# First-half operands and low-rank product moved into the output projection's block, gate/up tiles 0 and 1 side by side, layer 3's A by chunks

## The chip, the cores and the metric

One core of a Trainium2 chip runs the whole program. The metric is the device time of one execution in microseconds (us). The core has TensorE for matmuls (PE; PEld is its weight load), VectorE (DVE), ScalarE (ACT), GpSimd (POOL) and SyncE (SP), which issues most DMAs; POOL issues the indirect ones (gathers). Each engine runs its own list of instructions in order, and semaphores tie the lists together.

## The reference

1024 tokens (32 sequences of 32) of width 512 go through four residual layers. Layer 0 is attention over a paged cache and ends in a projection `Wo`. Layers 1 to 3, cut to what matters:

```python
def lora_add(base, inp, A, B):                      # A, B chosen per sequence
    t = jnp.einsum('bri,bni->bnr', A[idx], inp)     # rank 16
    return base + jnp.einsum('bor,bnr->bno', B[idx], t) * 0.5
gate = lora_add(x @ W_gate.T, x, A_gate, B_gate)    # 512 -> 1376
up   = lora_add(x @ W_up.T,   x, A_up,   B_up)
act  = jax.nn.silu(gate) * up
x = x + lora_add(act @ W_down.T, act, A_down, B_down)   # layer 1
x = x + einsum(einsum(x, B2[id2]), A2[id2])             # layer 2, rank 16, B first, then A
x = x + x @ W3.T + einsum(einsum(x, A3[id3]), B3) * 0.5 # layer 3, rank 32
```

All of it is computed to fp32 precision.

## The kernel before, in words

x is kept transposed in SBUF (`x_t`: 128 partitions, 4 chunks of 128 features, 1024 tokens). A large product in fp32 is made of three passes (`product3`, L113 to L123): both operands are split into a rounded part `_hi` (by ACT, a Copy) and the rest `_lo` (by DVE, a subtraction), and PE adds lo\*hi, hi\*hi and hi\*lo in one PSUM bank. Small products run on plain fp32 operands; each shows as two matmul records in the trace.

The program is a chain of blocks, one list for each engine; at a block's end every engine waits for all the others (L999 is the end of the output projection's block). Two blocks matter here.

`project_out` (L984 to L1090): eight steps k over the heads, for each the two halves h of the tokens; step k uses buffers k % 2. PSUM bank c \* 2 + h holds chunk c of half h. After the last step of a half, DVE adds that half's four banks to x (L1089). Meanwhile POOL gathers layer 1's low-rank tables, SP loads gate/up tiles 0 and 1 (L1122), and ACT arranges the tables (`arrange`, L1169).

`tail` (L1175 on): layers 1 to 3 for 512 tokens, twice: `body(0, True)` is the first half and a loop of one step the second. In order on PE: the low-rank product of gate and up (L1369); for each of 11 tiles f of 128 features `gate` (24 matmuls of 512 columns for gate and up into banks 4, 5 or 6, 7, then the rank part L1345, which needs the gathered `b_gu`) and `t_down` of the tile before (L1359, which needs that tile's activation from ACT L1487 and DVE L1573); `W_down` (11 steps k of 12 matmuls into banks 4 to 7); its rank part (L1390); layer 2's B (L1403) and A (L1411); layer 3's A (L1419, all 4 groups in one bank, started when DVE has added layer 2 to all four chunks), `W3`, layer 3's B (L1435).

At the start of the first half DVE clears two tables (L1600, L1601), then ACT and DVE split the half's x (L1475, L1555) and gate/up tiles 0 and 1 (L1457, L1542). SP loads b3, two tiles of `W_down` and then gate/up tile f once tile f - 2 has been split (L1247, L1122, L1267). POOL gathers four tables `b_gu`, and then layer 3's A.

Of the kernel before, what the change touches and what calls it, by code (L numbers as in the profile page):

```python
# [21 lines left out]
F32R = mybir.dt.float32r  # L22
# [5 lines left out]
P = 128  # L28
BANK = 512
# [96 lines left out]
def bank(ps, n, width=BANK):  # L126
    return ps[:, n * BANK:n * BANK + width]
# [856 lines left out]
def project_out(nc, sem, a, s, t, ps, wo, tf):  # L984


    with ExitStack() as ctx:
        sb = lambda name, shape, dt=F32: ctx.enter_context(nc.sbuf_tensor(name, shape, dt))
        w, o = wo["w"], wo["o"]
        w_hi = [sb(f"w_out_hi{n}", [P, REP, HID], F32R) for n in range(2)]  # L990
        w_lo = [sb(f"w_out_lo{n}", [P, REP, HID], F32R) for n in range(2)]
        o_hi = [sb(f"o_hi{n}", [P, REP, BATCH, SEQ], F32R) for n in range(2)]
        o_lo = [sb(f"o_lo{n}", [P, REP, BATCH, SEQ], F32R) for n in range(2)]
        hi_done, lo_done, used, added = sem("wo_hi"), sem("wo_lo"), sem("wo_used"), sem("wo_added")
        HALVES = TOK // BANK
        PER_K = HALVES * REP
        seqs = lambda h: slice(h * BATCH // HALVES, (h + 1) * BATCH // HALVES)

        with nc.Block() as block:  # L999
# [25 lines left out]
            @block.tensor  # L1025
            def _(pe):
                def body(it, first, last):
                    for n in range(2):
                        for h in range(HALVES):
                            for r in range(REP):  # L1030

                                pe.wait_ge(lo_done, (it * 2 + n) * PER_K + h * REP + r + 1)
                                for c in range(CH):
                                    cols = slice(c * P, c * P + P)
                                    mm = product3(nc, bank(ps, c * HALVES + h),
                                                  (w_hi[n][:, r, cols], w_lo[n][:, r, cols]),
                                                  (o_hi[n][:, r, seqs(h), :], o_lo[n][:, r, seqs(h), :]),
                                                  first and n == 0 and r == 0, last and n == 1 and r == REP - 1)
                            mm.then_inc(used, 1)

                body(0, True, False)
                with pe.Fori(1, HK // 2 - 1) as it:
                    body(it, False, False)
                body(HK // 2 - 1, False, True)

            @block.scalar
            def _(act):
# [18 lines left out]
                for k in range(GU_STEPS):  # L1066
                    arrange(nc, act, tf, 0, k)

            @block.vector
            def _(dve):  # L1070
# [31 lines left out]
def tail_first(nc, sem, ctx):  # L1102
# [72 lines left out]
def tail(nc, sem, a, s, t, ps, tf):  # L1175
# [4 lines left out]
    with ExitStack() as ctx:  # L1180
        sb = lambda name, shape, dt=F32: ctx.enter_context(nc.sbuf_tensor(name, shape, dt))
        DN_N = FCH + CH
        w_gu = tf["w"]
        w_hi = [sb(f"w_gu_hi{n}", [P, 2, CH, P], F32R) for n in range(2)]
        w_lo = [sb(f"w_gu_lo{n}", [P, 2, CH, P], F32R) for n in range(2)]
        w_dn = [sb(f"w_dn{n}", [P, HID]) for n in range(2)]
# [9 lines left out]

        x_hi, x_lo = sb("x_half_hi", [P, CH, HALF], F32R), sb("x_half_lo", [P, CH, HALF], F32R)
        gated = [sb(f"gated{n}", [P, HALF]) for n in range(2)]
# [9 lines left out]
        b_gu_in, b_dn_in, a2_in, b3_in = sem("b_gu_in"), sem("b_dn_in"), sem("a2_in"), sem("b3_in")  # L1208
        w_hi_done, w_lo_done, w_used = sem("w_gu_hi"), sem("w_gu_lo"), sem("w_gu_used")
        dn_in = [sem(f"w_dn_in{n}") for n in range(2)]  # L1210
        dn_hi_done, dn_lo_done, dn_used = sem("w_dn_hi"), sem("w_dn_lo"), sem("w_dn_used")
        x_hi_done, x_lo_done, x3_hi_done, x3_lo_done = sem("xh_hi"), sem("xh_lo"), sem("x3_hi"), sem("x3_lo")
        t_mm, t_done, t_dn_mm = sem("t_mm"), sem("t_done"), sem("t_dn_mm")
        cleared = sem("t_cleared")
# [22 lines left out]
        with nc.Block() as block:  # L1237
# [76 lines left out]
            def _(pe):  # L1314
                def t_bank(h, first, k):

                    if not first or k >= 2:
                        pe.wait_ge(t_done, h * T_N + max(k - 1, 0))
                    return bank(ps, 2 + k % 2)

                def x_at(h, c, lo, width):
                    return t["x"][:, c, bass.ds(h * HALF + lo, width)]

                def gate(h, first, f):
# [13 lines left out]
                    last.then_inc(w_used, 1)  # L1338
                    if f == 0:
                        pe.wait_ge(b_gu_in, (h + 1) * GPH2 * 16)  # L1340
                        pe.wait_ge(t_done, h * T_N + T_GU + 1)
# [8 lines left out]
                def t_down(h, first, f):  # L1350
# [11 lines left out]
                    mm.then_inc(t_dn_mm, 1)  # L1362

                def body(h, first):
                    dst = t_bank(h, first, T_GU)
                    for g in range(GPH2):
                        pe.wait_ge(arranged, h * AR_N + done_after("a_gu", 2 * CH, g))
                        for c in range(CH):
                            last = nc.tensor.matmul(dst[:, g * GTOK2:g * GTOK2 + GTOK2], gu_t[g][:, c, :],  # L1369
                                                    x_at(h, c, g * GTOK2, GTOK2), start=(c == 0), stop=(c == CH - 1))  # L1370
                    last.then_inc(t_mm, 1)
                    for f in range(FCH):
# [5 lines left out]
                    for k in range(FCH):  # L1378
                        pe.wait_ge(dn_lo_done, h * DN_N + k + 1)
                        pe.wait_ge(hid_lo_done, h * FCH + k + 1)  # L1380
                        for c in range(CH):
                            cols = slice(c * P, c * P + P)
                            last = product3(nc, bank(ps, 4 + c), (dn_hi[k % 2][:, cols], dn_lo[k % 2][:, cols]),
                                            (hid_hi[:, k, :], hid_lo[:, k, :]), k == 0, False)
                        last.then_inc(dn_used, 1)
                    pe.wait_ge(b_dn_in, (h + 1) * GPH * 16)
# [20 lines left out]
                    pe.wait_ge(a2_in, (h + 1) * GPH * 16)  # L1407
                    pe.wait_ge(t_done, h * T_N + T_2 + GPH)
                    for c in range(CH):
# [3 lines left out]
                        last.then_inc(acc_mm, 1)  # L1413

                    pe.wait_ge(added, h * A_N + A_3)
                    dst = t_bank(h, first, T_3)
                    for g in range(GPH3):
                        for c in range(CH):
                            last = nc.tensor.matmul(dst[:, g * GTOK3:g * GTOK3 + GTOK3], a3_t[g][:, c, :],  # L1419
                                                    x_at(h, c, g * GTOK3, GTOK3), start=(c == 0), stop=(c == CH - 1))  # L1420
# [23 lines left out]
            def _(act):  # L1444
# [22 lines left out]
                def body(h, first):  # L1467
# [43 lines left out]
            def _(dve):  # L1511
# [52 lines left out]
                def body(h, first):  # L1564
                    rest_x(h, x_lo, x_hi, x_hi_done, x_lo_done)
                    for f in range(2):
                        rest_gate(h, f)
# [25 lines left out]
                    own(h, T_3, t_3[:, :, :], bank(ps, 2 + T_3 % 2).rearrange("p (g x) -> p g x", g=GPH3), LORA_SCALE,  # L1593
                        mask4.unsqueeze(1).to_broadcast([P, GPH3, GTOK3]))
# [92 lines left out]
```

## Time and profile before

| | |
|---|---|
| median of 3 runs | 1478.27 us (1472.33, 1478.27, 1479.79) |
| the profiled execution's own time | 1475.98 us |
| its span in the profile | 1474.2 us |
| busy in the span: PE, PEld, DVE, ACT, POOL | 95%, 85%, 70%, 62%, 57% |
| output projection's block | about 989 to 1171.6 us |
| tail, first half; second half | 1171.6 to 1325; 1325 to 1474 us |

The page cuts the span into 40 slices: PE is at 8 or 9 tenths in nearly all, DVE and ACT fall to 2 to 4 tenths in the tail. So in the tail a microsecond counts where PE stands still or runs at the lower clock, and the views to read are PE's waits, its timeline, and the stretches with their granted clock.

### The profile page before, as it was taken

Reading aid. Unit: us, or ns where it says so; the run is one execution under the profiler, and the core shown is the slowest. Engines: PE = TensorE matmul, PEld = TensorE weight load, DVE = VectorE, ACT = ScalarE, POOL = GpSimd, SP = SyncE. Lnnn points to the kernel's source line nnn. Section 1 sums busy time; section 2 is a strip of 40 time slices with the busy share of each in tenths; the row PEclk is TensorE's granted clock in tenths of the full one; section 3 lists DMA queues with packets and bytes.
Section 4 is the critical chain, followed back from the end, with each engine's and each line's share of the span. In section 5 each row is a group of like instructions: output and inputs, shape, how many; then the busy total and the mean of one; then the engine's idle time right before and its main releaser. Section 6 shows DMA issues by size and latency. Waiting matters only on the chain. (4 is left out here: it accounts for less than half of the span.)

```text
span 1474.2 us, 32045 instructions
## 1 busy us (share of the span) xinstructions
PE 1407.5 (95%) x9304; PEld 1251.7 (85%) x9304; DVE 1026.8 (70%) x2344; ACT 915.4 (62%) x2166; POOL 839.4 (57%) x1127
## 2 busy tenths in 40 slices
PE   6999999998999999999999999989999989999998
PEld 4878888878999999999999999978888767777776
DVE  8999999618999999989999998974323323243324
ACT  5878888737888888878888887864323123232321
POOL 6556565547777778777787877837000145553500
PEclk9999999999999999999999999999999999999999
DMA  5223234387889888888888897949340143354321
GB/s 169 87 86 143 114 120 165 105 301 234 274 280 292 275 278 274 280 278 276 272 274 279 283 293 245 302 163 352 129 171 0 52 150 114 84 192 135 101 58 50
DMA packets 194528, 284.96 MB, mean 193 GB/s; under 512 B 17441, under 2 KB 153377, under 8 KB 188962
## 3 DMA queue, kind: packets, MB, share of 16 engines
q1 hardware_dynamic: 163490, 184.27, 38.3%
q0 software_dynamic: 30976, 99.90, 19.9%
q8 instruction: 34, 0.56, 0.2%
q14 instruction: 28, 0.23, 0.0%
HBM read 240.06 MB, written 44.04 MB: 193 GB/s over the span
## 5 line engine op out<-in xcount | busy, mean ns | idle before, releaser
L850 PE MATMUL ps<-probs_t,v_pages 128*128 128x128 f32 x2048 | 272.1, 276 | 4.3 <-ACT probs_new_t L887 2.4
L901 ACT ACTIVATE probs<-probs,low 128x544 f32<-128x544 f32 x256 | 192.1, 750 | 106.2 <-DVE low L945 105.9
L850 PEld LDWEIGHTS ps<-probs_t,v_pages 128*128 128x128 f32 x2048 | 249.8, 192 | 8.2 <-ACT probs_new_t L887 2.7
L938 DVE TENSOR_TENSOR k_lo<-k_pages,k_hi 128x576 fp32r<-128x576 f32 x256 | 199.1, 778 | 44.6 <-ACT k_hi L878 44.6
L121 PE MATMUL ps<-k_hi,q_lo 128*128 128x272 f32 x512 | 171.2, 334 | 21.2 <-issue 12.0
L945 DVE CUSTOM_DVE_ANT_0 probs<-ps,mask 128x544 f32<-128x544 f32 x256 | 183.0, 715 | 0.0
L878 ACT ACTIVATE k_hi<-k_pages 128x576 fp32r<-128x576 f32 x256 | 170.6, 668 | 5.7 <-DMA k_pages<-in_k_pages 4.8
L932 DVE TENSOR_SCALAR probs<-probs,inv 128x544 f32<-128x544 f32 x256 | 146.8, 573 | 38.2 <-PE ps L123 4.5
L121 PE MATMUL ps<-w_qkv_hi,x_lo 128*128 128x512 f32 x384 | 160.0, 417 | 11.3 <-POOL w_qkv_lo L606 9.8
L223 POOL DMA_INDIRECT v_pages<-in_v_rows,v_rows_now x128 | 129.3, 1010 | 58.7 <-issue 30.3
L210 POOL DMA_INDIRECT k_pages<-in_k_pages,k_rows_now x128 | 130.6, 1020 | 55.2 <-issue 27.2
L622 POOL TENSOR_TENSOR turned<-m 128x512 f32<-128x512 f32 x80 | 103.1, 1289 | 101.2 <-ACT normed L461 65.5
L886 ACT ACTIVATE probs_t<-ps 128x512 f32<-128x512 f32 x256 | 148.9, 582 | 17.8 <-PE ps L838 17.7
L835 PE MATMUL ps<-consts,probs 128*128 128x128 f32 x1024 | 154.1, 273 | 0.6 <-DVE probs L932 0.6
L787 POOL TENSOR_TENSOR q_lo<-q,q_hi 128x128 fp32r<-128x128 f32 x256 | 141.4, 553 | 20.5
L123 PE MATMUL ps<-w_qkv_lo,x_hi 128*128 128x512 f32 x384 | 152.2, 396 | 0.0
L122 PE MATMUL ps<-w_qkv_hi,x_hi 128*128 128x512 f32 x384 | 151.3, 394 | 0.0
L123 PE MATMUL ps<-k_lo,q_hi 128*128 128x272 f32 x512 | 149.6, 292 | 0.0
L122 PE MATMUL ps<-k_hi,q_hi 128*128 128x272 f32 x512 | 149.4, 292 | 0.0
L835 PEld LDWEIGHTS ps<-consts,probs 128*128 128x128 f32 x1024 | 122.9, 141 | 1.0 <-DVE probs L932 1.0
L785 POOL CAST q_hi<-q 128x128 fp32r<-128x128 f32 x256 | 108.0, 422 | 25.1 <-POOLq L302 11.9
L121 PEld LDWEIGHTS ps<-k_hi,q_lo 128*128 128x128 f32 x512 | 97.7, 191 | 27.2 <-issue 18.7
(138 smaller groups left out, 3265.9 us busy)
## 6 DMA issues: line engine op xcount, KB each, us to landing
k_pages<-in_k_pages SPq DMA_DIRECT2D x384, 128.0 KB
q_scratch<-k_pages SPq DMA_DIRECT2D x8, 2048.0 KB, 7.3
q<-q_scratch SPq DMA_DIRECT2D x32, 512.0 KB
o_scratch<-o_t SPq DMA_DIRECT2D x32, 512.0 KB
o_in<-o_scratch SPq DMA_DIRECT2D x16, 1024.0 KB, 8.7
w_qkv<-in_w_qkv SPq DMA_DIRECT2D x11, 1024.0 KB, 8.8
w_gu<-in_w_gu SPq DMA_DIRECT2D x22, 512.0 KB, 3.5
k_pages<-k_scratch SPq DMA_DIRECT2D x64, 128.0 KB
```

What stands on the lines that cost most here:

```text
L121: nc.tensor.matmul(dst, ll, rh, start=start, stop=False)
L122: nc.tensor.matmul(dst, lh, rh, start=False, stop=False)
L123: return nc.tensor.matmul(dst, lh, rl, start=False, stop=stop)
L787: nc.gpsimd.tensor_tensor(q_lo[slot][:, :], q[n][:, h, :], q_hi[slot][:, :], ALU.subtract)\
L835: nc.tensor.transpose(ps[:, (4 + b) * BANK + c * P:(4 + b) * BANK + c * P + P], src[:, CHUNK[c]:CHUNK[c] + P], ident)
L850: nc.tensor.matmul(dst, vg[n][:, c, h * D:h * D + D], pt[b][:, c, :], start=(c == 0), stop=False)
L878: nc.scalar.activation(k_hi[j % RING][:, :, :], kg[n][:, :, h, :], ACT.Copy).then_inc(k_hi_done, 1)
L886: nc.scalar.activation(pt[b][:, :, :].rearrange("p c x -> p (c x)"), bank(ps, 4 + b), ACT.Copy)
L901: nc.scalar.activation(p[:, :], p[:, :], ACT.Exp, bias=low[b][:, 0:1], scale=-1.0, accum_out=tot[b][:, :]).then_inc(exp_done, 1)
L932: nc.vector.tensor_scalar(p[:, :], p[:, :], inv[j % 2][:, 0:1], None, ALU.mult).then_inc(prob_done, 1)
L938: nc.vector.tensor_tensor(k_lo[j % RING][:, :, :], kg[n][:, :, h, :], k_hi[j % RING][:, :, :], ALU.subtract)\
L945: nc.vector.tensor_tensor_reduce(out=pr[j % PROBS][:, :].rearrange("p (g x) -> p g x", g=2), in0=score_banks(j), in1=mask[j // HK][:, :].r ...
```

## The change

1. The rounded and rest parts of the first half's x, and of gate/up tile 0, are made in `project_out`'s block: ACT after DVE's additions of half 0, DVE between its additions of half 0 and half 1. They lie in the space of `o_hi0` and `w_out_hi0` (buffers 0 are last read in step 6).
2. The first half's low-rank product of gate and up is issued by PE at the end of that block, behind its last projection matmul.
3. In the first half, `gate` and its rank part are two functions. The matmuls of tiles 0 and 1 come first, then the rank parts of 0 and 1, then tile 2, its rank part, and `t_down` of 0 and 1.
4. In both halves the first step of `W_down` for output chunks 2 and 3 comes ahead of the last `t_down`.
5. In both halves layer 2's A goes group by group (each after its own half of the middle product), and layer 3's A goes chunk by chunk, into four banks in place of one.

```diff
+    x_half, w_gate = first_half(tf)          # project_out
...
     body(HK // 2 - 1, False, True)           # PE
+    pe.wait_ge(added, CH)
+    low_rank_gate(nc, pe, t, ps, tf, 0, 0)
...
     for k in range(GU_STEPS):                # ACT
         arrange(nc, act, tf, 0, k)
+    for c in range(CH):
+        act.wait_ge(added, c + 1)
+        nc.scalar.activation(x_half[0][:, c, :], t["x"][:, c, 0:HALF], ACT.Copy).then_inc(tf["x_hi_done"], 1)
+    act.wait_ge(tf["w_in"][0], 16)
+    nc.scalar.activation(w_gate[0], tf["w"][0][:, :, :, :], ACT.Copy).then_inc(tf["w_hi_done"], 1)
...
     for h in range(HALVES):                  # DVE
+        if h == 1:
+            for c in range(CH):
+                dve.wait_ge(tf["x_hi_done"], c + 1)
+                nc.vector.tensor_tensor(x_half[1][:, c, :], t["x"][:, c, 0:HALF], x_half[0][:, c, :], ...
+            dve.wait_ge(tf["w_hi_done"], 1)
+            nc.vector.tensor_tensor(w_gate[1], tf["w"][0][:, :, :, :], w_gate[0], ALU.subtract)...
         dve.wait_ge(used, (HK - 1) * HALVES + h + 1)
...
+def low_rank_gate(nc, pe, t, ps, tf, h, at):
+    dst = bank(ps, 2)
+    for g in range(GPH2):
+        pe.wait_ge(tf["arranged"], h * len(ARRANGE) + 2 * g + 2)
+        for c in range(CH):
+            last = nc.tensor.matmul(dst[:, g * GTOK2:g * GTOK2 + GTOK2], tf["gu_t"][g][:, c, :],
+                                    t["x"][:, c, bass.ds(at + g * GTOK2, GTOK2)], start=(c == 0), stop=(c == CH - 1))
+    last.then_inc(tf["t_mm"], 1)
...
                 def body(h, first):          # tail, PE
+                    if first:
+                        gate(h, first, 0)
+                        gate(h, first, 1)
+                        gate_rank(h, 0)
+                        gate_rank(h, 1)
+                    else:
+                        pe.wait_ge(t_done, h * T_N)
+                        low_rank_gate(nc, pe, t, ps, tf, h, h * HALF)
+                    for f in range(2 if first else 0, FCH):
                         gate(h, first, f)
+                        gate_rank(h, f)
+                        if first and f == 2:
+                            t_down(h, first, 0)
                         if f >= 1:
                             t_down(h, first, f - 1)
+                    down(h, 0, (2, 3))
                     t_down(h, first, FCH - 1)
+                    down(h, 0, (0, 1)).then_inc(dn_used, 1)
+                    for k in range(1, FCH):
+                        down(h, k, range(CH)).then_inc(dn_used, 1)
...
-                    pe.wait_ge(t_done, h * T_N + T_2 + GPH)
-                    for c in range(CH):
-                        for g in range(GPH):
+                    for g in range(GPH):
+                        pe.wait_ge(t_done, h * T_N + T_2 + g + 1)
+                        for c in range(CH):
...
-                    pe.wait_ge(added, h * A_N + A_3)
+                    for c in range(CH):
+                        pe.wait_ge(added, h * A_N + A_2 + c + 1)
+                        for g in range(GPH3):
+                            last = nc.tensor.matmul(bank(ps, g, GTOK3), a3_t[g][:, c, :], ...
...
-                    for f in range(2):       # ACT and DVE of the tail, first half
+                    for f in range(1 if first else 0, 2):
```

PE at the end of the output projection, before. L123 is the last projection matmul, `gu_t0` to `gu_t3` are the arranged tables of the low-rank product, L999 and L1313 are the two branches around the block's end, L121 is gate/up tile 0:

```order
L123 MATMUL ps<-o_lo1,w_out_hi1 128x512
L999 UNCONDITIONAL_BRANCH
L1313 UNCONDITIONAL_BRANCH [waits barrier_Pool_Activation_PE_DVE_SP_release]
L1369 MATMUL ps<-x_t,gu_t0 128x128 [waits arranged]
L1369 MATMUL ps<-x_t,gu_t0 128x128 x3
L1369 MATMUL ps<-x_t,gu_t1 128x128 [waits arranged]
L1369 MATMUL ps<-x_t,gu_t1 128x128 x3
L1369 MATMUL ps<-x_t,gu_t2 128x128 [waits arranged]
L1369 MATMUL ps<-x_t,gu_t2 128x128 x3
L1369 MATMUL ps<-x_t,gu_t3 128x128 [waits arranged]
L1369 MATMUL ps<-x_t,gu_t3 128x128 x3
L121 MATMUL ps<-x_half_hi,w_gu_lo0 128x512 [waits xh_lo,w_gu_lo]
```

and now (L1158 is the low-rank product, L1000 and L1357 the branches; `x_space` and `w_space` hold the x parts and tile 0):

```order
L123 MATMUL ps<-o_lo1,w_out_hi1 128x512
L1158 MATMUL ps<-x_t,gu_t0 128x128 [waits arranged,wo_added]
L1158 MATMUL ps<-x_t,gu_t0 128x128 x3
L1158 MATMUL ps<-x_t,gu_t1 128x128 [waits arranged]
L1158 MATMUL ps<-x_t,gu_t1 128x128 x3
L1158 MATMUL ps<-x_t,gu_t2 128x128 [waits arranged]
L1158 MATMUL ps<-x_t,gu_t2 128x128 x3
L1158 MATMUL ps<-x_t,gu_t3 128x128 [waits arranged]
L1158 MATMUL ps<-x_t,gu_t3 128x128 x3
L1000 UNCONDITIONAL_BRANCH
L1357 UNCONDITIONAL_BRANCH [waits barrier_Pool_Activation_PE_DVE_SP_release]
L121 MATMUL ps<-x_space,w_space 128x512 [waits xh_lo,w_gu_lo]
```

The 16 products of `gu_t` stand ahead of the block's end instead of behind it, and tile 0 is what PE does first behind it.

DVE at the same place, before (L1089 adds the banks of half 0, then of half 1; L1600 clears a table of the tail):

```order
L1089 TENSOR_TENSOR x_t<-x_t,ps 128x512 [waits wo_used]
L1089 TENSOR_TENSOR x_t<-x_t,ps 128x512 x3
L1089 TENSOR_TENSOR x_t<-x_t,ps 128x512 [waits wo_used]
L1089 TENSOR_TENSOR x_t<-x_t,ps 128x512 x3
L999 UNCONDITIONAL_BRANCH
L1510 UNCONDITIONAL_BRANCH [waits barrier_Pool_Activation_PE_DVE_SP_release]
L1600 MEMSET t_dn0 128x256
```

and now (L1106 adds, L1098 makes the x parts, L1101 tile 0's rest):

```order
L1106 TENSOR_TENSOR x_t<-x_t,ps 128x512 [waits wo_used]
L1106 TENSOR_TENSOR x_t<-x_t,ps 128x512 x3
L1098 TENSOR_TENSOR x_space<-x_t,x_space 128x512 [waits xh_hi] x4
L1101 TENSOR_TENSOR w_space<-w_gu0,w_space 128x1024 [waits w_gu_hi]
L1106 TENSOR_TENSOR x_t<-x_t,ps 128x512 [waits wo_used]
L1106 TENSOR_TENSOR x_t<-x_t,ps 128x512 x3
L1000 UNCONDITIONAL_BRANCH
L1571 UNCONDITIONAL_BRANCH [waits barrier_Pool_Activation_PE_DVE_SP_release]
L1662 MEMSET t_dn0 128x256
```

The four subtractions of x and the one of tile 0 stand between the two groups of additions; before, they stood behind the clearing in the tail.

PE in layers 2 and 3, first half, before (`t_20`, `t_21` are the two groups of layer 2's middle product, `a2_0`, `a2_1` their tables, L1419 is layer 3's A with the tables in `gu_t0` to `gu_t3`):

```order
L1411 MATMUL ps<-t_20,a2_0 128x256 [waits t_done,a2_in]
L1411 MATMUL ps<-t_21,a2_1 128x256
L1411 MATMUL ps<-t_20,a2_0 128x256
L1411 MATMUL ps<-t_21,a2_1 128x256
L1411 MATMUL ps<-t_20,a2_0 128x256
L1411 MATMUL ps<-t_21,a2_1 128x256
L1411 MATMUL ps<-t_20,a2_0 128x256
L1411 MATMUL ps<-t_21,a2_1 128x256
L1419 MATMUL ps<-x_t,gu_t0 128x128 [waits t_done,acc_added]
L1419 MATMUL ps<-x_t,gu_t0 128x128 x3
L1419 MATMUL ps<-x_t,gu_t1 128x128 x4
```

and now (L1471 and L1480):

```order
L1471 MATMUL ps<-t_20,a2_0 128x256 [waits t_done,a2_in]
L1471 MATMUL ps<-t_20,a2_0 128x256 x3
L1471 MATMUL ps<-t_21,a2_1 128x256 [waits t_done]
L1471 MATMUL ps<-t_21,a2_1 128x256 x3
L1480 MATMUL ps<-x_t,gu_t0 128x128 [waits acc_added]
L1480 MATMUL ps<-x_t,gu_t1 128x128
L1480 MATMUL ps<-x_t,gu_t2 128x128
L1480 MATMUL ps<-x_t,gu_t3 128x128
L1480 MATMUL ps<-x_t,gu_t0 128x128 [waits acc_added]
L1480 MATMUL ps<-x_t,gu_t1 128x128
```

The wait for both groups became one for each, and the wait for all four chunks of x before layer 3's A became one for each chunk of four products.

## Rows read from the trace of the kernel before

**Rows 1.** PE's waits in total: line waited for, us in total, times, longest us.

```profile
PE ps L1345 <- DMA b_gu<-in_b_gu,tail_rows_now: 4.8, 1, 4.8
...
PE ps L1411 <- DVE t L1524: 2.2, 2, 1.1
...
PE ps L1359 <- DVE gated L1573: 1.7, 2, 0.8
PE ps L1419 <- DVE x_t L1562: 1.6, 2, 0.8
```

**Rows 2.** PE's timeline, start of the tail: start, us busy, engine, line, work [idle before].

```profile
1168.44 0.39 PE L123 MATMUL ps<-o_lo,w_out_hi 128*128 128x512 f32 x1
1171.67 5.38 PE L1369 MATMUL ps<-x_t,gu_t 128*128 128x128 f32 x32 [2.84 <-PEq L999]
...
1187.30 2.08 PE L1345 MATMUL ps<-t_gu,b_gu 64*128 64x128 f32 x16 [4.76 <-DMA b_gu<-in_b_gu,tail_rows_now]
...
1203.63 1.16 PE L1345 MATMUL ps<-t_gu,b_gu 64*128 64x128 f32 x16
1204.72 0.66 PE L1359 MATMUL ps<-gated,dn_t 128*64 128x128 f32 x8
```

**Rows 3.** The chain of waits, one undisturbed tile of the first half: start, us, work.

```profile
1218.42 1.09 PE ps L1345 x16
1219.51 0.59 PE ps L1359 x8
...
1225.78 1.09 PE ps L1345 x16
```

**Rows 4.** Stretches: length, busy by engine, PE's granted clock, DMA share, GB/s.

```profile
1172.00:1174.00 2.00, 2.00 (x11) 2.00 (x11) 1.95 (x6) 2.00 (x5) 1.33 (x2) 0.50 0.53 177
1174.00:1176.00 2.00, 2.00 (x16) 2.00 (x15) 2.00 (x4) 2.00 (x3) 1.70 (x2) 0.76 0.92 268
...
1192.00:1194.00 2.00, 2.00 (x10) 1.61 (x9) 0.83 (x2) 0.01 (x1) 1.70 (x2) 0.99 0.32 84
```

**Rows 5.** PE's timeline, the same low-rank product in the second half.

```profile
1325.06 3.73 PE L1369 MATMUL ps<-x_t,gu_t 128*128 128x128 f32 x32
```

**Rows 6.** DVE's timeline from the last projection step to gate/up tile 2.

```profile
1157.99 2.48 DVE L1089 TENSOR_TENSOR x_t<-x_t,ps 128x512 f32<-128x512 f32 x4 [24.14 <-PE ps L123]
1168.87 2.48 DVE L1089 TENSOR_TENSOR x_t<-x_t,ps 128x512 f32<-128x512 f32 x4 [8.40 <-PE ps L123]
...
1172.89 2.50 DVE L1555 TENSOR_TENSOR x_half_lo<-x_t,x_half_hi 128x512 fp32r<-128x512 f32 x4
...
1191.00 1.23 DVE L1542 TENSOR_TENSOR w_gu_lo<-w_gu,w_gu_hi 128x1024 fp32r<-128x1024 f32 x1 [0.26 <-ACT w_gu_hi L1457]
```

**Rows 7.** ACT's timeline, start of the tail.

```profile
1171.65 2.19 ACT L1475 ACTIVATE x_half_hi<-x_t 128x512 fp32r<-128x512 f32 x4 [37.48 <-PEq L999]
1173.74 1.99 ACT L1457 ACTIVATE w_gu_hi<-w_gu 128x1024 fp32r<-128x1024 f32 x2
```

**Rows 8.** DMA issues at 1176.4 to 1177.2 us: work, KB, us to landing.

```profile
w_gu<-in_w_gu SPq DMA_DIRECT2D x1, 512.0 KB, 8.6
b_gu<-in_b_gu,tail_rows_now POOLq DMA_INDIRECT x1, 10.7
```

**Rows 9.** The same at 1177.2 to 1179 us.

```profile
w_gu<-in_w_gu SPq DMA_DIRECT2D x1, 512.0 KB, 10.1
```

**Rows 10.** Timeline, PE at the last tile's activation, first half.

```profile
1265.09 0.66 PE L1359 MATMUL ps<-gated,dn_t 128*64 128x128 f32 x8 [0.83 <-DVE gated L1573]
```

**Rows 11.** PE's timeline, layers 2 and 3, first half.

```profile
1302.55 3.69 PE L1411 MATMUL ps<-t,a 128*128 128x256 f32 x16 [1.11 <-DVE t L1524]
1307.02 3.84 PE L1419 MATMUL ps<-x_t,gu_t 128*128 128x128 f32 x32 [0.78 <-DVE x_t L1562]
```

**Rows 12.** DVE's timeline there.

```profile
1301.20 1.21 DVE L1524 SCALAR_TENSOR_TENSOR t<-ps,consts 64x128 f32<-64x128 f32 x4
1303.69 0.69 DVE L1562 TENSOR_TENSOR x_t<-x_t,ps 128x512 f32<-128x512 f32 x1 [1.28 <-PE ps L1411]
```

More of the change, by code:

```diff
@@ L1116, in tail_first, with first_half @@
         "idx_done": sem("tail_idx"), "gather_go": sem("tail_gather_go"),
-    }
+        "x_space": sb("x_space", [P, REP, BATCH, SEQ], F32R),
+        "w_space": sb("w_space", [P, REP, HID], F32R),
+        "x_hi_done": sem("xh_hi"), "x_lo_done": sem("xh_lo"),
+        "w_hi_done": sem("w_gu_hi"), "w_lo_done": sem("w_gu_lo"), "t_mm": sem("t_mm"),
+    }
+def first_half(tf):
+    flat = tf["x_space"][:, :, :, :].rearrange("p r b s -> p (r b s)")
+    x = [flat[:, n * CH * HALF:(n + 1) * CH * HALF].rearrange("p (c x) -> p c x", c=CH) for n in range(2)]
+    flat = tf["w_space"][:, :, :].rearrange("p r e -> p (r e)")
+    size = 2 * CH * P
+    w = [flat[:, n * size:(n + 1) * size].rearrange("p (m c x) -> p m c x", m=2, c=CH) for n in range(2)]
+    return x, w
+def low_rank_gate(nc, pe, t, ps, tf, h, at):
[6 more added lines that the diff above has]
+    last.then_inc(tf["t_mm"], 1)
 def load_gate(sp, a, tf, f):
@@ L1183, in tail @@
         w_gu = tf["w"]
-        w_hi = [sb(f"w_gu_hi{n}", [P, 2, CH, P], F32R) for n in range(2)]
-        w_lo = [sb(f"w_gu_lo{n}", [P, 2, CH, P], F32R) for n in range(2)]
+        (x_hi, x_lo), (w_hi0, w_lo0) = first_half(tf)
+        w_hi = [w_hi0, sb("w_gu_hi1", [P, 2, CH, P], F32R)]
+        w_lo = [w_lo0, sb("w_gu_lo1", [P, 2, CH, P], F32R)]
         w_dn = [sb(f"w_dn{n}", [P, HID]) for n in range(2)]
@@ L1338, in gate, with gate_rank @@
                     last.then_inc(w_used, 1)
+                def gate_rank(h, f):
                     if f == 0:
@@ L1362, in t_down, with down @@
                     mm.then_inc(t_dn_mm, 1)
-                def body(h, first):
-                    dst = t_bank(h, first, T_GU)
-                    for g in range(GPH2):
-                        pe.wait_ge(arranged, h * AR_N + done_after("a_gu", 2 * CH, g))
-                        for c in range(CH):
[L1369 to L1372, printed above, removed]
+                def down(h, k, chunks):
+                    pe.wait_ge(dn_lo_done, h * DN_N + k + 1)
+                    pe.wait_ge(hid_lo_done, h * FCH + k + 1)
+                    for c in chunks:
+                        cols = slice(c * P, c * P + P)
+                        last = product3(nc, bank(ps, 4 + c), (dn_hi[k % 2][:, cols], dn_lo[k % 2][:, cols]),
+                                        (hid_hi[:, k, :], hid_lo[:, k, :]), k == 0, False)
+                    return last
@@ L1407, in body @@
                     pe.wait_ge(a2_in, (h + 1) * GPH * 16)
-                    pe.wait_ge(t_done, h * T_N + T_2 + GPH)
-                    for c in range(CH):
-                        for g in range(GPH):
+                    for g in range(GPH):
+                        pe.wait_ge(t_done, h * T_N + T_2 + g + 1)
+                        for c in range(CH):
                             last = nc.tensor.matmul(bank(ps, 4 + c)[:, g * GTOK:g * GTOK + GTOK],
                                                     a2[g][:, c * P:c * P + P], t_2[g][:, :], start=True, stop=True)
-                        last.then_inc(acc_mm, 1)
-                    pe.wait_ge(added, h * A_N + A_3)
[L1416 to L1419, printed above, removed]
+                            if g == GPH - 1:
+                                last.then_inc(acc_mm, 1)
+                    for c in range(CH):
+                        pe.wait_ge(added, h * A_N + A_2 + c + 1)
+                        for g in range(GPH3):
+                            last = nc.tensor.matmul(bank(ps, g, GTOK3), a3_t[g][:, c, :],
                                                     x_at(h, c, g * GTOK3, GTOK3), start=(c == 0), stop=(c == CH - 1))
@@ L1473, in body @@
                         place(h, k)
-                    for c in range(CH):
+                    for c in range(0 if not first else CH, CH):
                         nc.scalar.activation(x_hi[:, c, :], t["x"][:, c, bass.ds(h * HALF, HALF)], ACT.Copy)\
                           .then_inc(x_hi_done, 1)
-                    for f in range(2):
+                    for f in range(1 if first else 0, 2):
                         split_gate(h, first, f)
@@ L1564, in body @@
                 def body(h, first):
-                    rest_x(h, x_lo, x_hi, x_hi_done, x_lo_done)
-                    for f in range(2):
+                    if not first:
+                        rest_x(h, x_lo, x_hi, x_hi_done, x_lo_done)
+                    for f in range(1 if first else 0, 2):
                         rest_gate(h, f)
```

26 lines of the change are left out of this document (11 added, 15 removed).

## The prediction

> **What bounds the kernel now.** The page comes first: PE is busy 95% of the span, and in the tail DVE and ACT are busy a fifth to four tenths, so the tail's time is PE's, plus what PE loses. The list of PE's waits says where it loses: 4.8 us once before the rank part of gate/up tile 0, for the gathered tables, and, twice each (once in each half), about 1.1 us before layer 2's A, 0.83 us before the last `t_down` and 0.78 us before layer 3's A [rows 1, 10, 11]. PE's timeline at the start of the tail shows one more, 2.84 us at the block's end [rows 2]. The view of stretches adds what no wait shows: after such a wait PE works at half its clock. The granted clock is 0.50 (1.2 GHz) from 1172 to 1174, and full again (2.4 GHz) at about 1175.0, since 0.76 over 1174 to 1176 is half a stretch at each level [rows 4]. The low-rank product takes 5.38 us there and 3.73 in the second half [rows 2, 5]; tile 0's rank part takes 2.08 against 1.16 [rows 2].
>
> **Start of the first half.** The gathers pin it, so I count from L = 1187.30, when the tables are there and the first rank part starts [rows 2]. Before, tile 3 starts when `t_down` of tile 1 is through, at 1204.72 + 0.59 = 1205.31, which is L + 18.0 [rows 2, 3].
>
> After the change PE goes on from its last projection matmul, which starts at 1168.44, into the low-rank product without a pause: at the upper level 3.73 us, to 1172.4 [rows 2, 5]. The release of the block took 0.32 us before (DVE's last addition ended at 1168.87 + 2.48 = 1171.35, PE began at 1171.67) [rows 2, 6]; PE now comes last there, and with the same release the tail begins at 1172.7, 1.05 us later than before. One tile's 24 matmuls take 1225.78 - 1219.51 - 0.59 = 5.68 us [rows 3], so tile 0 ends at 1178.4 and tile 1 at 1184.1. Tile 1 does not wait: its rounding is half of 1.99 us and its rest 1.23 us behind four short clearings, all done by about 1175.5 [rows 6, 7].
>
> Then PE stands again for the tables, until L'. How L' stands to L is shown by no row, so it is bounded. POOL issues its gathers 1.05 us later, and by that alone L' = L + 1.05. Against that, the DMA engines were only 0.53 busy in 1172 to 1174 [rows 4], and SP asks for tiles 2 and 3 now at about 1174 and 1175 and not at 1176.6 and after 1177.2: the same bytes start earlier in relation to the block, which fills that gap; the low end is L - 0.5. The high end is the shift and what tile 3 takes ahead of the last gather. Tile 2 landed 8.6 us after its issue (about 1185.2), the last gather 10.7 after its own (1187.3), tile 3 10.1 after an issue past 1177.2, so at 1187.3 or up to 1 us later [rows 8, 9]: all three ended together, and at most about 1 us of tile 3 can move ahead. High end L + 2.0. I take L + 0.8, nearest to the plain shift.
>
> The Trainium skill, "DMA: Bandwidth & Descriptors", section "Queues, rings and completion order", says that each DMA engine takes turns, packet by packet, between the queues that have work for it. That speaks against this change: SP's tiles, asked for earlier, would take every second turn from the gathers from the start. By it alone L' would be near L + 1.5, and the sum below 0.7 us smaller. That a 512 KB tile took 8.6 and 10.1 us beside the gathers [rows 8, 9] agrees with turns being shared.
>
> From L' on: two rank parts at half clock, about 2.0 us each, to L' + 4.0. Tile 2 then needs its rest, which hangs on the first rank part through ACT (activation, then the rounding of tile 2) and DVE; it ended at 1191.00 + 1.23, L + 4.93 [rows 6], so tile 2 starts at L' + 5.0, after a wait of 1 us that the tile 1 matmuls used to hide. Then 5.68 for tile 2, 1.09 for its rank part, 2 x 0.59 for `t_down` of 0 and 1 [rows 3]: tile 3 starts at L' + 12.95. That is 18.0 - 12.95 = 5.06 us less, less the shift of L'.
>
> The clock can take some of it. After the restart at 1171.67 the upper level was back in 3.3 us, after that at 1187.30 in 4.7 (0.99 over 1192 to 1194) [rows 2, 4]. Either would fall within the two rank parts here, before tile 2. But the 1 us wait comes in between, and no row shows a restart with such a gap. Bounds: nothing, or tile 2 wholly at the lower level, 5.68 x 0.85 = 4.8 us (0.85 from 2.08 against about 1.1). I take 0.3, near the low end, as both restarts came back in time. Sum of this part: 5.06 - 0.8 - 0.3 = 4.0 us; bounds -1.7 and 5.6.
>
> **The moved splits.** DVE's additions of half 0 end at 1157.99 + 2.48 = 1160.5; four x rests 2.50 and one tile's rest 1.23 end at 1164.2; the additions of half 1 are due at 1168.87 [rows 6]. ACT's four roundings (2.19) and half of 1.99 fit in its 37 us of idle time [rows 7]. Cost nothing, with a cover of 4.6 us; past that, every microsecond would be one on the path. What they leave free in the tail is already in the times above.
>
> **The first step of `W_down` ahead of the last `t_down`.** Six matmuls, 6 x 5.68 / 24 = 1.4 us, stand where PE waited 0.83 us for the last activation [rows 3, 10]. Their inputs belong to tile 0 and are long made, and their banks 6 and 7 belong to tile 9. I take 0.7 a half (0.83 less a little for the two extra changes of product; bounds 0.4 and 0.83): 1.4 us.
>
> **Layers 2 and 3.** DVE makes the middle product in four operations, 1.21 us from 1301.20 [rows 12]; the first group is ready after two, at 1301.8, and PE started at 1302.55, 0.14 after the last [rows 11]. So PE starts 0.6 earlier, and the second group is there before the first one's four products (1.8 us) are through. The price of the new order: chunk 0 is complete after 5 of 8 products and not after 2, 2.3 us after the start, at 1304.25; DVE began 0.2 us after that before [rows 12], adds four chunks in 2.48 [rows 6] and ends at 1307.0, as before. Layer 3's A, chunk by chunk in 3.84 us, starts when layer 2's A ends, at 1305.65; its last chunk is wanted at 1308.5 and is there. So its 0.78 us wait goes too [rows 11], and it ends at 1309.5, 1.4 us earlier. `W3` next needs DVE's rest of chunk 0, at 1307.6: not late. Two halves: 2.8 us; bounds 1.2 (only the first wait) and 3.8 (both waits whole, 1.11 + 0.78).
>
> **Sum.** 4.0 + 1.4 + 2.8 = 8.2 us, against the profiled execution's 1475.98 (span 1474.2, 1.8 around it): 1467.8. The median of the three runs is 2.3 us above that execution, and from it the sum gives 1470.1. I take the middle, 1469.
>
> **Rivals.**
> *The tables and the clock take the gain back.* L' at L + 1.5 to 2, and half of tile 2 at the lower level: the first part gives 5.06 - 1.7 - 2.4 = 1 us, the whole 5.2, the time 1472. For it: the wait is not removed but met again by 3.2 to 5 us of standing, after which half clock is certain, and the gap before tile 2 is new. Against it: the DMA engines have the same bytes to move, and both restarts recovered within 4.7 us.
> *All of it works.* L' at L, no clock cost, 0.83 and 1.6 a half: 5.06 + 1.66 + 3.2 = 9.9 us, 1467. For it: the DMA gap at 1172; against: POOL cannot start before the block ends.
> *Slower: the lower level stays.* PE meets tile 2 after 4 us of small products and a gap; if the upper level is not given back then, each tile costs 4.8 us more. The gain of 8.2 is gone after 1.7 tiles and the time 0.5% longer after 3.3; four tiles give 1469 + 19 = 1488. Against it: from tile 2 on PE has no gap, and dense matmuls brought the clock back each time.
> *The change does not do it.* DVE is not through with x and tile 0 when the last projection ends, and the tail starts late by what is missing; with 4.6 us eaten and 4 more, the first part is gone: 1473 to 1477. Against it: every operand is there 4 us before.
>
> **How the numbers follow.** Forecast 0.58, give-back 0.26, all of it 0.09, slower 0.05, not done 0.02. About 0.5%, 7.4 us, is what a measurement of this kernel can tell from no change. The forecast's own 7 to 9.5 us lies mostly above that (0.8 of 0.58), the third case wholly: faster 0.55. The rest of the forecast, give-back and not done: same 0.39. Slower 0.06, with a little for what I do not see. The range takes the bounds of the first part on one side (gain 3, from the higher median) and the best case on the other, with the spread of the runs: 1462.5 to 1476.
>
> **What would show it.** Low-rank product at 1168.7 for 3.7 us at full clock; first tile matmul at 1172.7; first rank part at 1188.1 after 4 us of waiting; tile 2 at 1193, tile 3 at 1201; no wait of PE on the activation before the last `t_down`; layer 3's A without a wait, 1.4 us after less time in each half. It is wrong if the tables come after 1189.3, if the lower clock reaches into tile 3, or if a wait on DVE appears at the block's end or before layer 3's A.

## The result, and the profile after

The changed kernel takes 1466.84 us (median of 13 runs, 1463.80 to 1474.69), the kernel before 1475.85 us (13 runs). The ratio is 0.9936, with a 95% interval of 0.9919 to 0.9952: 0.64% faster, about 9.4 us. The forecast was 1469.0 us.

The page of the changed kernel's profiled execution (1469.24 us), its span and its busy times by engine:

```profile
span 1467.4 us, 32046 instructions
...
PE 1410.2 (96%) x9304; PEld 1255.5 (86%) x9304; DVE 1029.0 (70%) x2344; ACT 911.0 (62%) x2166; POOL 833.8 (57%) x1127
```

In this execution the last projection matmul starts at 1170.46 and not at 1168.44 [rows 2]. Of these 2.02 us, 1.88 are there already at the first matmul of the projection (993.70 and 991.82), behind blocks that the change does not touch. So all times below are counted from P, the start of the last projection matmul. From P to the end of the span it was 305.76 us before and is 296.94 now: 8.82 us less.

PE's waits from there on (line waited for, us in total, times, longest us):

```profile
PE ps L1392 <- DMA b_gu<-in_b_gu,tail_rows_now: 4.6, 1, 4.6
PE ps L121 <- DVE w_space L1603: 2.0, 2, 1.2
PE ps L1471 <- DVE t L1585: 1.0, 2, 0.5
PE ps L121 <- PEq L1000: 0.5, 1, 0.5
```

Against [rows 1], the waits ahead of the last `t_down` (now L1406) and of layer 3's A (L1480) are gone, that of layer 2's A (L1471) is 0.5 us a half and not 1.1, and the block's end costs 0.5 us and not 2.84 [rows 2]. The wait for the tables stands at nearly its old length, 4.6 against 4.8. A wait of 1.2 us for tile 2's rest (L1603) is new; the other 0.8 us of that row, at the second half's first tile, were there before.

PE's timeline from the block's end to tile 3's rank part:

```profile
1170.46 0.40 PE L123 MATMUL ps<-o_lo,w_out_hi 128*128 128x512 f32 x1
1170.69 3.74 PE L1158 MATMUL ps<-x_t,gu_t 128*128 128x128 f32 x32
1174.90 0.47 PE L121 MATMUL ps<-x_space,w_space 128*128 128x512 f32 x1 [0.47 <-PEq L1000]
...
1190.62 3.69 PE L1392 MATMUL ps<-t_gu,b_gu 64*128 64x128 f32 x32 [4.59 <-DMA b_gu<-in_b_gu,tail_rows_now]
...
1195.51 0.50 PE L121 MATMUL ps<-x_space,w_space 128*128 128x512 f32 x1 [1.20 <-DVE w_space L1603]
...
1201.19 1.16 PE L1392 MATMUL ps<-t_gu,b_gu 64*128 64x128 f32 x16
1202.29 1.09 PE L1406 MATMUL ps<-gated,dn_t 128*64 128x128 f32 x16
...
1208.98 1.16 PE L1392 MATMUL ps<-t_gu,b_gu 64*128 64x128 f32 x16
```

The low-rank product costs 3.74 us at full clock where it cost 5.38 [rows 2]. The tables come at P + 20.16; before it was P + 18.86. The mark for the start as a whole is tile 3's rank part, called "rank 3" from here on: 1208.98 is P + 38.52, and before it was 1210.99 - 1168.44 = P + 42.55. The start gave 4.03 us. The rows of the kernel before, tile 0's first matmul and rank 3:

```profile
1176.81 0.47 PE L121 MATMUL ps<-x_half_hi,w_gu_lo 128*128 128x512 f32 x1
...
1210.99 1.16 PE L1345 MATMUL ps<-t_gu,b_gu 64*128 64x128 f32 x16
```

The stretches there (length, busy by engine, PE's granted clock, DMA share, GB/s):

```profile
1188.00:1190.00 2.00, 0.00 (x0) 0.00 (x0) 0.00 (x0) 0.00 (x0) 1.40 (x2) 1.00 0.94 348
1190.00:1192.00 2.00, 1.38 (x14) 1.38 (x16) 0.00 (x0) 0.00 (x0) 1.43 (x2) 0.69 0.43 117
1192.00:1194.00 2.00, 2.00 (x22) 2.00 (x20) 0.69 (x1) 1.34 (x2) 1.66 (x2) 0.50 0.19 66
1194.00:1196.00 2.00, 0.80 (x6) 0.48 (x5) 1.77 (x3) 2.00 (x5) 1.70 (x2) 0.96 0.12 33
```

While PE stands the granted clock still reads 1.00. It falls at about 1190.8, just after PE has gone on (0.69 over two us: 0.76 at the upper level, 1.24 at the lower), and is back at about 1194.2, before tile 2. The lower level so covers just the two rank parts.

PE's timeline in layers 2 and 3, first half:

```profile
1299.23 3.69 PE L1471 MATMUL ps<-t,a 128*128 128x256 f32 x16 [0.48 <-DVE t L1585]
1302.76 3.73 PE L1480 MATMUL ps<-x_t,gu_t 128*128 128x128 f32 x32
1306.25 0.48 PE L121 MATMUL ps<-hidden_hi,w_dn_lo 128*128 128x512 f32 x1
```

Here [rows 11] answer: from layer 2's A to layer 3's A it is 3.53 us and was 4.47.

The gain by place: 4.03 in the start, 0.68 and 0.72 at the last `t_down` (rank part of tile 10 to `W_down`'s rank part, 33.23 to 32.55 in the first half, 33.26 to 32.54 in the second), 1.69 and 1.66 in layers 2 and 3: 8.78 of the 8.82 us.

### The profile page after: what moved, and what is told of

Its sections match the earlier page's. It is cut to its first block and busy times, and to the rows that moved or that the text cites. A ratio compares the mean times of both kernels' runs of the same rounds, so it can differ in the third digit from the quotient of the medians.

```text
span 1467.4 us, 32046 instructions
## 1 busy us (share of the span) xinstructions
PE 1410.2 (96%) x9304; PEld 1255.5 (86%) x9304; DVE 1029.0 (70%) x2344; ACT 911.0 (62%) x2166; POOL 833.8 (57%) x1127
## 5 line engine op out<-in xcount | busy, mean ns | idle before, releaser
L121 PE MATMUL ps<-k_hi,q_lo 128*128 128x272 f32 x512 | 172.1, 336 | 16.2 <-DVE k_lo L938 7.8
L121 PE MATMUL ps<-w_qkv_hi,x_lo 128*128 128x512 f32 x384 | 160.3, 417 | 9.7 <-POOL w_qkv_lo L606 8.3
L123 PE MATMUL ps<-w_qkv_lo,x_hi 128*128 128x512 f32 x384 | 152.4, 397 | 0.0
L123 PE MATMUL ps<-k_lo,q_hi 128*128 128x272 f32 x512 | 150.6, 294 | 0.0
L787 POOL TENSOR_TENSOR q_lo<-q,q_hi 128x128 fp32r<-128x128 f32 x256 | 136.5, 533 | 20.5
L785 POOL CAST q_hi<-q 128x128 fp32r<-128x128 f32 x256 | 112.6, 440 | 26.7 <-POOLq L302 11.6
L121 PEld LDWEIGHTS ps<-k_hi,q_lo 128*128 128x128 f32 x512 | 98.6, 193 | 22.1 <-issue 13.5
```

The costliest lines, as they stand in the source:

```text
L121: nc.tensor.matmul(dst, ll, rh, start=start, stop=False)
L123: return nc.tensor.matmul(dst, lh, rl, start=False, stop=stop)
L787: nc.gpsimd.tensor_tensor(q_lo[slot][:, :], q[n][:, h, :], q_hi[slot][:, :], ALU.subtract)\
```

## The experiments

The theory behind the forecast, called the pin theory in the expectations: the start hangs on the gathered tables, which POOL asks for only behind the block's end. It follows, though the prediction does not say so, that moving operands ahead does nothing by itself; the time comes from work that PE finds to do before the tables are there. Its rivals: the operands and the early low-rank product give the gain by themselves; or SP's earlier tile loads slow the gathers.

**The ends alone.** Parts 1 to 3 are undone.

```diff
-                pe.wait_ge(added, CH)
-                low_rank_gate(nc, pe, t, ps, tf, 0, 0)
...
-                        gate(h, first, 0)
-                        gate(h, first, 1)
-                        gate_rank(h, 0)
-                        gate_rank(h, 1)
```

> Only the two changes at the end of each half stay (first step of W_down ahead of the last t_down; layer 2's A by groups and layer 3's A by chunks); the start of the first half is as before. Times are counted from P, the start of the last projection matmul. Pin theory (the first half's start hangs on the arrival of the gathered tables): tile 3 starts where it did before, P + 36.9, and what is left is the ends' 0.7 and 1.7 us a half: 4.8 us less than before. Rival (the operands made early are the gain, the ends only move waits about): under 2 us.

Ratio 0.9966 (0.9952 to 0.9980), about 5.0 us. Its waits of PE (L1375 is the rank part, L1141 the low-rank product, L1445 layer 2's A):

```profile
PE ps L1375 <- DMA b_gu<-in_b_gu,tail_rows_now: 5.0, 1, 5.0
PE ps L1141 <- PEq L999: 2.8, 1, 2.8
PE ps L1445 <- DVE t L1559: 1.0, 2, 0.5
```

Those of the start are as before, those of the last `t_down` and of layer 3's A are gone. Rank 3 stands at 1211.53 - 1168.73 = P + 42.80, near where it was. So parts 4 and 5 give their 5 us without the rest.

**The start alone.** Parts 4 and 5 are undone.

```diff
-                    down(h, 0, (2, 3))
                     t_down(h, first, FCH - 1)
-                    down(h, 0, (0, 1)).then_inc(dn_used, 1)
+                    down(h, 0, range(CH)).then_inc(dn_used, 1)
...
-                        pe.wait_ge(t_done, h * T_N + T_2 + g + 1)
+                    pe.wait_ge(t_done, h * T_N + T_2 + GPH)
...
-                        pe.wait_ge(added, h * A_N + A_2 + c + 1)
+                    pe.wait_ge(added, h * A_N + A_3)
```

> Only the changes at the start of the first half stay; both ends of the halves are as before. Pin theory: tables at P + 20.2, tile 3 at P + 32.8, 4.0 us less than before, and the waits of 0.83, 1.1 and 0.78 us back in each half. Rival: nearly the whole 9 us.

Ratio 0.9974 (0.9956 to 0.9992), about 3.8 us; rank 3 at 1209.92 - 1170.91 = P + 39.01, 3.54 us earlier than before. Its waits ahead of the last `t_down`, layer 2's A and layer 3's A are those of [rows 1] again (1.7, 2.2 and 1.6 us in total). The two sets add up: 5.0 + 3.8 against about 9.4 for both.

**Operands early, tiles not side by side.** The rank part of each tile follows its tile again; the rest of the change stays.

```diff
-                    if first:
-                        gate(h, first, 0)
-                        gate(h, first, 1)
-                        gate_rank(h, 0)
-                        gate_rank(h, 1)
...
-                    for f in range(2 if first else 0, FCH):
+                    for f in range(FCH):
```

> As the changed kernel, but in the first half tile 0's rank part stands again right behind tile 0's matmuls, then tile 1, its rank part, and so on. Pin theory: PE comes to the tables earlier and only waits longer, about 10 us; tables at P + 20.2, tile 3 18.0 us after them as before, at P + 38.2, which is 1.3 us later than in the kernel before; with the ends 3.5 us less than before in all. Rival (what the early operands take off PE's path, 2.4 us of standing and 1.7 us of half clock, is kept): tile 3 at P + 33, 8.5 to 9 us less in all.

Ratio 0.9976 (0.9956 to 0.9995), about 3.5 us; parts 4 and 5 alone gave 5.0. Its first rank part:

```profile
1191.51 2.08 PE L1392 MATMUL ps<-t_gu,b_gu 64*128 64x128 f32 x16 [10.11 <-DMA b_gu<-in_b_gu,tail_rows_now]
```

PE is ready for the tables at 1191.51 - 10.11 = 1181.40, P + 10.13, where it was P + 14.10 [rows 2]: 4.0 us earlier. The tables come at P + 20.24, 1.4 us later, and PE stands 10.11 us for them, where it stood 4.76. Rank 3 is at 1214.51 - 1171.27 = P + 43.24, 0.7 us later than before (1.3 were expected). Operands made early gain nothing by themselves, which rules out that rival.

**Tiles side by side, operands late.** Parts 1 and 2 are undone.

```diff
-                pe.wait_ge(added, CH)
-                low_rank_gate(nc, pe, t, ps, tf, 0, 0)
...
                     if first:
+                        low_rank_gate(nc, pe, t, ps, tf, 0, 0)
                         gate(h, first, 0)
                         gate(h, first, 1)
```

> As the changed kernel, but the x parts, tile 0's parts and the low-rank product are made at the start of the tail, as before; tiles 0 and 1 still stand side by side ahead of their rank parts. Pin theory: tile 0 from P + 8.4, tile 1 ends at P + 19.7, after the tables (P + 18.9), so PE does not wait for them and its clock does not fall; it waits 1.7 us for tile 2's rest; tile 3 at P + 31.6, 1.2 us earlier than in the changed kernel; 10 us less than before in all. Rival: the start gives nothing without the early operands: tile 3 at P + 36, under 6 us in all.

Ratio 0.9940 (0.9922 to 0.9958), about 8.9 us, which can't be told from the whole change; rank 3 at 1208.80 - 1170.22 = P + 38.58 against 38.52. The new order of the rank parts alone carries the gain of the start. PE's timeline at the first rank parts and at tile 2:

```profile
1189.66 2.06 PE L1375 MATMUL ps<-t_gu,b_gu 64*128 64x128 f32 x32
...
1193.73 0.74 PE L121 MATMUL ps<-x_space,w_space 128*128 128x512 f32 x1 [2.01 <-DVE w_space L1586]
...
1201.01 1.16 PE L1375 MATMUL ps<-t_gu,b_gu 64*128 64x128 f32 x16
...
1208.80 1.16 PE L1375 MATMUL ps<-t_gu,b_gu 64*128 64x128 f32 x16
```

The tables are waited for no more, the rank parts run at full clock (2.06 us against 3.69), and tile 2 starts at P + 23.5, 1.5 us earlier than in the changed kernel. The expected 10 us were missed for what comes then: tile 2 takes 1201.01 - 1193.73 = 7.28 us and not 5.68. The granted clock of the stretches says why:

```profile
1193.00:1194.00 1.00, 0.27 (x1) 0.27 (x2) 1.00 (x2) 1.00 (x3) 0.91 (x1) 0.91 0.23 66
1194.00:1195.00 1.00, 1.00 (x3) 0.81 (x3) 0.95 (x3) 1.00 (x2) 0.69 (x2) 0.50 0.53 86
...
1197.00:1198.00 1.00, 1.00 (x6) 0.77 (x5) 0.00 (x0) 0.00 (x0) 0.71 (x1) 0.88 0.82 184
```

After a stop of only 2.01 us the clock falls 0.1 us after the first matmul of tile 2 has started and comes back at about 1197.2. The price is 7.28 - 5.68 = 1.6 us, the same as on the changed kernel's rank parts (3.69 - 2.06). So rank 3 is where the whole change has it because two effects of one size meet: tile 2 starts 1.5 us earlier and takes 1.6 us longer.

**SP's tiles behind the tables.** SP asks for tile 2 only when the four tables are there.

```diff
                         if not first or f >= 2:
                             sp.wait_ge(w_lo_done, h * FCH + max(f - 1, 0))
+                            if first and f == 2:
+                                sp.wait_ge(b_gu_in, GPH2 * 16)
                             load_gate(sp, a, tf, f)
```

> As the changed kernel, but SP asks for gate/up tile 2 (and so for tile 3 behind it) only when the four tables are there. If SP's loads take turns from the gathers, the tables come up to 2.4 us earlier (1 MB at about 420 GB/s), at P + 18 to 19. If the gathers are paced by POOL's issue and their own rows, the tables stay at P + 20.2. The tiles come late here, so the whole time says nothing of this.

One run, 1466.53 us. PE's timeline:

```profile
1185.31 2.06 PE L1394 MATMUL ps<-t_gu,b_gu 64*128 64x128 f32 x32 [2.06 <-DMA b_gu<-in_b_gu,tail_rows_now]
...
1191.20 0.56 PE L121 MATMUL ps<-x_space,w_space 128*128 128x512 f32 x1 [3.84 <-DVE w_space L1605]
```

The tables come at 1185.31 - 1167.67, P + 17.64: 2.5 us earlier than in the changed kernel. The last gather lands 8.5 us after its issue and not 11.0. So SP's loads do hold the gathers up. The rank parts also run at full clock now (2.06 us). All of it is paid back at tile 2, which is late itself (3.84 us of waiting) and takes 1198.45 - 1191.20 = 7.25 us, as the clock falls behind this stop too. Rank 3 stands at 1206.23 - 1167.67 = P + 38.56, as without this edit.

**Tables gathered in the projection's block.** If arrival of the tables pins the start, an earlier gather is the remedy. POOL asks for them in `project_out`, once the splits of step 6 are made, into buffers 0 (`o_in0`, `w_out0`), which nothing reads after that, and one of their own. The two buffers are kept through the tail, and its small tiles `t_dn`, `t_2` and `t_3` move into them too, so rows of the tail now name `o_in`.

```diff
+                pool.wait_ge(lo_done, (HK - 1) * PER_K)
+                for g in range(GPH2):
+                    gather(nc, pool, a, tf, tf["b_gu"][g][:, :], "b_gu", I_NOW_G + g, tf["b_gu_in"])
...
+        "b_gu": [o0[:, 0:FPAD], o0[:, FPAD:2 * FPAD], w0[:, 0:FPAD], sb("b_gu3", [P, FPAD])], "b_gu_in": sem("b_gu_in"),
...
-                    for g in range(GPH2):
+                    for g in range(GPH2 if first else 0, GPH2):
```

> As the changed kernel, but POOL gathers the first half's four tables in the output projection's block, once step 6's operands are split (into the two input buffers that are free from there on, and one of its own). Pin theory: no wait for the tables, no half clock; tile 1 ends at P + 15.6, both rank parts at P + 17.8, then 1.8 us of waiting for tile 2's rest; tile 3 at P + 27.5, 5.3 us less than the changed kernel, 14 us less than the kernel before. Rival (SP's and POOL's transfers collide in the projection's block, or the tail's start has another limit close behind): under 2 us less than the changed kernel.

Ratio 0.9921 (0.9895 to 0.9947), about 11.6 us (4 runs). No wait for tables is left and rank 3 comes at 1201.60 - 1166.96 = P + 34.64, 3.9 us earlier than in the changed kernel, where 5.3 were expected. The miss is that of the fourth experiment: the pair of rank parts is followed by a stop of 2.01 us, and tile 2 takes 7.28 us. PE's timeline there:

```profile
1186.53 0.50 PE L121 MATMUL ps<-x_space,w_space 128*128 128x512 f32 x1 [2.01 <-DVE w_space L1610]
...
1193.81 0.72 PE L1399 MATMUL ps<-t_gu,o_in 64*128 64x128 f32 x8
```

And a stretch in tile 2, with a granted clock of 0.50:

```profile
1188.00:1189.00 1.00, 1.00 (x4) 0.81 (x3) 1.00 (x2) 0.73 (x2) 0.69 (x2) 0.50 0.87 336
```

**The same, and the old order.** With the tables there, nothing is left for tiles side by side to hide, and the stop is their price. The edit is the loop of the third experiment on top of the last one.

> As the one with early tables, but each rank part right behind its tile, as in the kernel before. Pin theory: with the tables there, nothing is gained by putting two tiles side by side, and the wait for tile 2's rest goes: tile 3 at P + 25.9, 6.9 us less than the changed kernel, 15.8 us less than the kernel before. Rival (side by side is better in itself): slower than with the tiles side by side.

Ratio 0.9894 (0.9873 to 0.9915), about 15.6 us; median 1459.73 us in 6 runs. PE's timeline at the projection's begin, at the tail's begin and at tile 3's rank part:

```profile
992.16 0.80 PE L121 MATMUL ps<-x_space,w_out_lo 128*128 128x512 f32 x1 [3.76 <-DVE o_lo L1091]
...
1173.22 0.47 PE L121 MATMUL ps<-x_space,w_space 128*128 128x512 f32 x1 [0.47 <-PEq L1001]
...
1200.32 0.71 PE L1399 MATMUL ps<-t_gu,o_in 64*128 64x128 f32 x8
```

PE's waits, from the last projection matmul to the end (L1469 is layer 2's A; the 0.8 us stand at the second half's first tile):

```profile
PE ps L1469 <- DVE o_in L1583: 1.0, 2, 0.5
PE ps L121 <- DVE w_space L1601: 0.8, 1, 0.8
PE ps L121 <- PEq L1001: 0.5, 1, 0.5
```

The start as one stretch:

```profile
1168.00:1200.00 32.00, 31.53 (x197) 25.82 (x196) 13.00 (x19) 11.04 (x16) 16.42 (x16) 1.00 0.44 140
```

PE is busy for 31.53 of 32 us at full clock, and rank 3 comes at 1200.32 - 1168.78, P + 31.54: 11.0 us earlier than before. PE waits for nothing between the block's end and rank 3, so what parts 1 and 2 save ahead of it, which gave nothing with late tables, should now count: tile 0 starts at P + 4.44, before it was 1176.81 - 1168.44 = P + 8.37. This is argued, as the early tables without these parts were not tried. The gathers cost nothing where they stand now: from the projection's first matmul to P it is 1168.78 - 992.16 = 176.62 us, and 1168.44 - 991.82 = 176.62 before. Against tiles side by side, rank 3 is 3.1 us earlier, and the six runs (1456.58 to 1461.56 us) all lie below the four of the sixth experiment (1461.59 to 1464.20). This kernel's interval lies below that of the changed kernel; the two were not timed side by side.

## Why the prediction came out as it did

The time, 1466.84 for 1469.0, was close and the side right. The time is the weaker test of it, as 1469.0 is the middle of two starting points, a median of three runs and one execution. The gain was 8.2 us by the forecast's sum, 8.82 in the two profiles and about 9.4 in the runs. By its own steps, counted from P:

- *Block's end.* Low-rank product 3.74 us at full clock, as forecast. The release took 0.47 us and not 0.32, so the tail begins 1.21 us later than before and not 1.05.
- *Cover of the moved splits.* DVE has 4.86 us idle between tile 0's rest and the additions of half 1, 4.6 were forecast; it costs nothing:

```profile
1164.81 1.22 DVE L1101 TENSOR_TENSOR w_space<-w_gu,w_space 128x1024 fp32r<-128x1024 f32 x1
...
1170.89 2.48 DVE L1106 TENSOR_TENSOR x_t<-x_t,ps 128x512 f32<-128x512 f32 x4 [4.86 <-PE ps L123]
```

- *The tables.* This step was off: L' - L is 1.30 and not 0.8. The plain shift was right: POOL issues the last gather at P + 9.09 and not P + 8.11, 0.98 us later (1.05 forecast). It lands after 11.0 us, where it took 10.7 [rows 8]; the first experiment, with the start as before, had 11.0 too, so these 0.3 us are no more than executions differ by. The last gather before:

```profile
1176.55 1.96 POOL L1142 DMA_INDIRECT b_gu<-in_b_gu,tail_rows_now  x1 [0.30 <-issue]
```

  and now, with the times to landing of the four:

```profile
1179.55 0.94 POOL L1185 DMA_INDIRECT b_gu<-in_b_gu,tail_rows_now  x1 [0.30 <-issue]
...
DMA to landing us min/median/max: 8.5/10.3/11.0
```

  The 0.25 us that the prediction took off, because SP's loads would fill a gap in DMA's work, did not come. SP asks for tile 2 at P + 5.6, as forecast, but DMA's share in the three stretches of 2 us from 1174 on is 0.23, 0.85 and 0.83, and before, from 1172 on, it was 0.53, 0.92 and 0.87. SP's loads do slow the gathers: without tiles 2 and 3 in between, the tables come 2.5 us earlier, as the fifth experiment shows. This agrees with the rule of turns that the Trainium skill states in "DMA: Bandwidth & Descriptors", section "Queues, rings and completion order". But the changed kernel loses to it hardly more than the kernel before: a 512 KB tile took 8.6 and 10.1 us beside the gathers before [rows 8, 9], and takes 8.7 and 10.5 now. The forecast treated that loss as something the change might bring; it was there already.
- *From the tables to tile 3.* 12.68 us against 12.95 forecast: two rank parts 3.69 (forecast 4.0), tile 2 at L' + 4.89 (5.0) behind a wait of 1.20 (1).
- *The clock.* The upper bound of 4.8 us has a slip: 2.08 against 1.1 gives 0.89 and not 0.85, so 5.1 us. 0.3 us were set down for tile 2 at the lower level; it cost nothing there, as the upper level was back at 1194.2. The stop that the bounds of this step were made for does bring the clock down, as the fourth and the sixth run show at 1.6 us; in the changed kernel it was 1.20 us, and began when the upper level had just come back.
- *The start's sum.* 4.0 forecast, 4.03 measured, out of three terms that each missed and cancelled: 5.06 was 5.33, the shift 0.8 was 1.30, the clock's 0.3 was 0. That the sum agrees is luck.
- *The last `t_down`.* 0.7 a half forecast, 0.68 and 0.72 measured.
- *Layers 2 and 3.* This is the term that was too small: 1.4 a half, measured 1.69 and 1.66. The first wait gave 0.63 (forecast 0.6). The second was counted as the 0.78 us of its idle time, but from layer 2's A to layer 3's A 0.94 went, and 0.11 more behind it. Where nothing waits, one group's first matmul starts inside the record of the group before: 1299.23 + 3.69 is 1302.92, and the next begins at 1302.76. That overlap is lost with a wait and comes back when it goes. `W3` was not late, as forecast.

The sum was 8.2 for 8.8 us. Of the rivals, "the tables and the clock take the gain back" is the one that the tables came near (a shift of 1.30 for its 1.5 to 2.0), and the clock did not. The prediction had PE stand 4 us for the tables again, and it stood 4.59; it did not say that this standing is what parts 1 and 2 save, so that they carry none of the gain. The fourth experiment shows it: the same start without them.

That the clock falls after a short stop only in some places is seen in the rows and not explained by them: 1.20 us before tile 2 in the changed kernel had no fall behind it, 2.01 us in two others had. A stop of 1.11 us behind matmuls at full clock had none either, before layer 2's A in the kernel before [rows 11], as the granted clock of the next stretch there shows (1.00):

```profile
1303.00:1305.00 2.00, 2.00 (x11) 1.75 (x10) 1.13 (x2) 0.59 (x1) 1.63 (x2) 1.00 0.80 187
```

The second experiment's 1.45 us ahead of tile 2 had none (1202.13 - 1196.47 = 5.66 us for that tile).

## What to carry to other kernels

Ask first what pins the start of a stage, and whether the work that is moved ahead of it reaches that pin. Here operands moved ahead gave nothing by themselves, and work put between the engine and its late transfer gave 4 us. The transfer itself asked for earlier gave 11 us together with the operands, and made the reordering a loss of 3. When a wait goes, count its idle time and the overlap of the groups on either side, here 0.1 to 0.2 us more.

## What the runs showed of the hardware that was not expected

The granted clock does not fall at a fixed time after PE stops. It fell about 2.7 us after the stop in the kernel before (stop at 1182.5, fall at 1185.2), 3.2 us with the wait of 10.11 us (1181.4 and 1184.6), and 4.7 us in the changed kernel (1186.0 and 1190.8), when PE had already gone on. The stretch of the kernel before in which it fell:

```profile
1185.00:1186.00 1.00, 0.00 (x0) 0.00 (x0) 0.00 (x0) 0.00 (x0) 0.92 (x1) 0.61 1.00 405
```

It also falls after stops as short as 2.01 us (fourth and sixth experiments), behind the restart, so that a short wait is paid for in the matmuls after it: 1.6 us, nearly as much as the wait itself.

The block's end takes PE 0.47 us where PE comes last (the changed kernel and all five experiments that keep its early low-rank product) and 0.32 us where DVE does [rows 2, 6].

The four gathers of the tables took 8.5 to 11.0 us beside SP's loads in the changed kernel, and 7.1 to 8.5 without its tiles 2 and 3 (fifth experiment). Asked for in the projection's block they took 5.5 (median of two), 6.7 and 7.2 us in the last experiment. Almost nothing else was moved there; the queues of that run from 1100 to 1140 (packets, MB, share), the gathers' and SP's:

```profile
q0 software_dynamic: 576, 2.88, 19.6%
...
q1 hardware_dynamic: 5, 0.00, 0.0%
```
